# A decoder layer on eight cores: where two gate blocks come from, and where tile A's stages stand

## The chip, the cores and the metric

The kernel runs on one Trainium2 chip with all 8 NeuronCores. Each core has a TensorE (PE; PEld in a profile is its weight load), a VectorE (DVE), a ScalarE (ACT), a GpSimd (POOL) and a SyncE (SP), which here only starts transfers. The cores do not talk to each other. The metric is device time in microseconds of the slowest core. The kernel before takes 86.08 us, the median of 3 runs (85.97 to 86.75).

## The reference

Input x is 4 sequences of 512 rows by 128. One decoder layer is computed in float32, three blocks, each added to its input:

- Self attention with 16 heads of 8 columns on the layer norm of x. Scores are `relu(q k)` times a gate, `(1 + exp(v)) / (1 + exp(v - w R))`, R the distance of the two positions and w, v one number per head. So a gate depends on the head and on the distance alone; it is a sigmoid of `w R - v`, and the factor `1 + exp(v)` is put into q. Then a causal softmax, the product with the values, and an output projection.
- Cross attention with one head on 77 context rows: layer norm, scores, softmax, product, projection.
- A feed-forward block: layer norm, layer norm with scale and bias, a 128 by 128 product plus its own input (`xattn`), up to 512 columns with gelu, down to 128, one more product (`next`; the two are folded into one matrix `w2n`) and gelu. Which of 8 experts is used depends on the row block only.

## The kernel before, in words

**Tiles.** A sequence of 512 rows is 4 blocks of 128, and two cores share it. Each owns two blocks: tile A, the earlier, attends to two blocks of keys, and tile B, the later, to three (a block X is common). The sixteen heads are done in groups of four, as 4 "ax" units (0 to 3, tile A and block X: 2 blocks of scores per head) and 4 "b" units (4 to 7, tile B: 3 blocks per head).

**A unit.** TensorE makes the scores of a unit in banks 0 to 3 (`scores`, L890). VectorE multiplies by the gate with a running maximum (`gates`, L613: L627 in units 0 to 3, L637 in 4 to 7), which frees the banks, and subtracts the maximum (`shifts`, L643). TensorE transposes the result (`turn_unit`, L915: two or three turns of four transposes, the last with a causal mask added at L934). ScalarE takes the exponential of each turn (`prob`, L448). TensorE multiplies by the values (`values`, L939), ScalarE copies (`o_copy`), TensorE transposes back (`turn_context`), ScalarE saves (`ctx_save`). The products of unit u are made in TensorE's turn of unit u + 1, after the scores of unit u + 2.

**Gates.** Gates of far blocks come from a strip: ScalarE makes the sigmoids of all distances once (L398), SyncE writes them to HBM (L267) and reads them back along diagonals in eight transfers (L273). Near gates are made in place: for units 0 and 1 by ScalarE, one activation per head (`make_gate`, L402); for units 2 and 3 GpSimd first forms `w R - v` (`weigh_gate`, L332, four instructions a unit), and ScalarE takes the sigmoid of four heads at once (L432). GpSimd masks the diagonal block (L321).

**Tail.** After attention each tile runs through about thirty named stages (`STAGES`): context, attn_out, attn_stats, xnorm, xscore, xmax, xprob, xout, xout_stats, fnorm, flat, xattn, up, hidden, next, act, y and their transposes (`_turn`), copies (`_copy`) and reciprocal roots (`_rstd`, on GpSimd). Tile A's stages up to `xattn_copy` stand inside units 5 to 7 (`A_AT`: unit and place), the rest beside B's (`A_AFTER`); B's run after unit 7.

**Order.** Nothing is scheduled by a program: every engine runs its own list, written out by hand, in order, and waits on semaphores. `A_AT` and `A_AFTER` are read by all engines, so that moving a stage there moves it in five lists. In a unit the places are start, early, mid, late and end; on TensorE "start" is ahead of the next unit's scores, "early" behind the last unit's value products, "mid" and "late" behind the first and second turn. On VectorE "early" lies between gates and shifts. `keep_warm` (L832) multiplies the identity by itself into a bank nobody reads; `WARM_BEFORE` says where and how often. `bias_rows` (L979) puts the feed-forward bias into the banks that `up` adds to.

## Time and profile before

| | |
|---|---|
| time before, median of 3 | 86.08 us (85.97 to 86.75) |
| the profiled execution's own time | 85.31 us |
| its span, slowest core (core 3) | 83.5 us |
| spans of all cores | 81.2 to 83.5 us |
| busy in the span: PE, DVE, ACT, POOL | 64.5, 44.3, 34.1, 20.4 us |
| HBM traffic | 4.24 MB read, 0.16 MB written |

The profile is of one execution, on the slowest core. Times in its views are microseconds from the span's start. A timeline row gives start, duration, engine, line, operation, output <- inputs, shape and count, and in brackets how long the engine had been idle and what ended that. A row of a chain of waits gives start, duration and what ran or was waited for. Lines are those of the kernel before. PE's durations are modelled, since its products overlap; a float32 product shows as two rows or as one. The granted clock is a share of 2.4 GHz.

### The profile page before, as it was taken

What the parts mean: (1) busy time and instruction counts of PE and PEld (TensorE: products, weight loads), DVE (VectorE), ACT (ScalarE), POOL (GpSimd) and SP (SyncE); (2) the same over time, 40 slices, a digit from 0 to 9 for tenths busy, and PEclk for the clock granted to TensorE, in tenths of its full rate; (3) what the DMA queues carried; (4) which work ended last, traced back from release to release, by engine and by line L of the source; (5) the groups of instructions that cost most, each with busy time, mean ns of one, the idle gap of its engine ahead of it and who ended that gap; (6) DMA issues with size and microseconds to landing.
All of it is one profiled execution on the core that took longest, in us unless ns stands there. A gap on an engine that the chain in (4) does not pass through costs nothing.

```text
span 83.5 us, 1500 instructions; the slowest of 8 cores (81.2 to 83.5 us)
## 1 busy us (share of the span) xinstructions
PE 64.5 (77%) x526; PEld 49.5 (59%) x526; DVE 44.3 (53%) x196; ACT 34.1 (41%) x82; POOL 20.4 (24%) x42
## 2 busy tenths in 40 slices
PE   1999989950029999998695868489679977999970
PEld 1989757820028695965363446359456944798850
DVE  0294249996740199995659857970251433513000
ACT  1565880043964373748147147216410119001130
POOL 6371329999950000000202002300000200500000
PEclk9999999999555899999999999975985555555597
DMA  0969235898789100000000000000000000001001
GB/s 6 272 142 286 87 32 54 158 133 191 136 166 338 61 0 8 0 0 0 4 0 0 8 0 0 0 0 0 0 4 0 0 0 8 0 0 31 0 0 31
DMA packets 5823, 4.50 MB, mean 54 GB/s; under 512 B 564, under 2 KB 5428, under 8 KB 5816
## 3 DMA queue, kind: packets, MB, share of 16 engines
q1 hardware_dynamic: 5528, 4.22, 23.5%
q10 hardware_dynamic: 288, 0.18, 0.7%
q8 instruction: 4, 0.07, 0.3%
q14 instruction: 3, 0.02, 0.1%
HBM read 4.24 MB, written 0.16 MB: 53 GB/s over the span
## 4 chain that ended last, share of the span: by engine, by line
PE 62%; POOL 11%; ACT 9%; DVE 9%; issue 6%; DVEq 0%; POOLq 0%; ACTq 0%
PE bank L930 13%; PE bank L832 8%; POOL gate L337 7%; PE bank L1030 4%; PE bank L979 4%; PE bank L1040 4%; PE bank L951 3%; PE bank L911 3%; ACT probT L454 3%; DVE zbuf L637 3%; PE bank L886 2%; PE bank L956 2%; PE bank L934 2%; ACT L390 2%; PE bank L1013 1%
## 5 line engine op out<-in xcount | busy, mean ns | idle before, releaser
L930 PE MATMUL bank<-ident,zbuf 128*128 128x128 f32 x80 | 14.3, 317 | 0.6 <-DVE zbuf L655 0.3
L454 ACT ACTIVATE probT<-bank 128x512 f32<-128x512 f32 x20 | 11.8, 595 | 6.6 <-PE bank L930 4.8
L930 PEld LDWEIGHTS bank<-ident,zbuf 128*128 128x128 f32 x80 | 10.5, 159 | 3.5 <-issue 1.8
L627 DVE CUSTOM_DVE_ANT_0 zbuf<-bank,gate 128x128 f32<-128x128 f32 x32 | 7.1, 283 | 7.2 <-issue 5.1
L832 PE MATMUL bank<-ident 128*128 128x128 f32 x34 | 8.4, 408 | 1.7 <-POOL ident L289 1.7
L637 DVE CUSTOM_DVE_ANT_0 zbuf<-bank,gate,m_xb 128x384 f32<-128x384 f32 x16 | 8.9, 613 | 0.1
L832 PEld LDWEIGHTS bank<-ident 128*128 128x128 f32 x34 | 7.6, 314 | 1.7 <-POOL ident L289 1.7
L951 PE MATMUL bank<-probT,v_all 128*9 128x128 f32 x64 | 2.9, 307 | 5.6 <-ACT probT L454 5.6
L462 ACT COPY o_sb<-bank 128x256 f32<-128x256 f32 (+1 forms) x8 | 2.6, 320 | 9.1 <-PE bank L956 5.4
L337 POOL TENSOR_SCALAR gate<-range_ax,small,neg_v 128x256 f32<-128x256 f32 x8 | 6.2, 788 | 0.0
L650 DVE SCALAR_TENSOR_TENSOR zbuf<-zbuf,m_ax 128x512 f32<-128x512 f32 x8 | 5.8, 759 | 0.1
L951 PEld LDWEIGHTS bank<-probT,v_all 128*9 128x9 f32 x64 | 1.5, 96 | 7.1 <-ACT probT L454 5.8
L655 DVE TENSOR_SCALAR zbuf<-zbuf,m_b 128x384 f32<-128x384 f32 x16 | 5.6, 414 | 0.0
L367 POOL TENSOR_TENSOR t_rstd<-t_rstd,mhalf 128x1 f32<-128x1 f32 x2 | 1.1, 553 | 16.8 <-DVE t_rstd L707 16.8
L373 POOL TENSOR_TENSOR t_rstd<-t_rstd,mhalf 128x1 f32<-128x1 f32 x4 | 2.1, 552 | 12.5 <-DVE t_rstd L707 12.5
L432 ACT ACTIVATE gate<-gate 128x1024 f32<-128x1024 f32 x2 | 2.1, 1057 | 6.4 <-POOL gate L337 6.4
L390 ACT ACT_TABLE_LOAD x3 | 3.8, 1283 | 1.7 <-PEq L1158 1.7
L956 PE MATMUL bank<-probT,v_all 128*9 128x128 f32 x96 | 3.4, 273 | 1.5 <-ACT ctx_b L471 1.5
L362 POOL TENSOR_TENSOR part_a<-ctx_ax,factor 128x144 f32<-128x144 f32 x1 | 0.6, 612 | 15.7 <-ACT ctx_ax L467 15.7
L405 ACT ACTIVATE gate<-range_ax,neg_v,small 128x256 f32<-128x256 f32 x8 | 4.4, 594 | 0.0
L956 PEld LDWEIGHTS bank<-probT,v_all 128*9 128x9 f32 x96 | 2.3, 90 | 3.2 <-ACT probT L454 2.7
L1030 PE MATMUL bank<-xat,w 128*128 128x128 f32 x16 | 3.9, 425 | 0.1
(166 smaller groups left out, 119.4 us busy)
## 6 DMA issues: line engine op xcount, KB each, us to landing
gate<-strip_scratch SPq DMA_DIRECT2D x8, 256.0 KB, 9.5
w2T<-in_w2T SPq DMA_DIRECT2D x1, 512.0 KB, 6.7
w<-in_w SPq DMA_DIRECT2D x1, 512.0 KB, 8.5
side<-in_side SPq DMA_DIRECT2D x1, 384.0 KB, 6.2
wproj<-in_proj SPq DMA_DIRECT2D x1, 192.0 KB, 3.3
side<-in_side SPq DMA_DIRECT2D x1, 170.0 KB, 4.1
res<-in_rows ACTq DMA_DIRECT2D x1, 128.0 KB, 3.0
res<-in_rows SPq DMA_DIRECT2D x1, 128.0 KB, 2.8
```

The lines of the kernel that those rows point to most:

```text
L337: pool.tensor_scalar(gate[:, u, r, 0:2 * P], range_ax[:, :], small[:, SM_W + g:SM_W + g + 1], neg_v[:, g:g + 1], ALU.mult, ALU.add).then_i ...
L390: nc.scalar.activation(table_probe[:, :], ident[0:1, 0:1], func)
L454: nc.scalar.activation(probT[:, u % 2, k * 512:(k + 1) * 512], bank_of_turn(n), ACT.Exp).then_inc(exped, 1)
L627: last = dve.tensor_tensor_reduce(zbuf[:, u % ZBUFS, z:z + P], bank[:, r, k * P:(k + 1) * P], gate[:, u, r, ABOVE[k]][:, ::-1], 1.0, 0.0, ...
L637: last = dve.tensor_tensor_reduce(zbuf[:, u % ZBUFS, r * 3 * P:(r + 1) * 3 * P], bank[:, r, 0:3 * P], gate[:, i, r, P:4 * P][:, ::-1], 1.0 ...
L650: dve.scalar_tensor_tensor(out=z, in0=z, scalar=0.0, in1=top, op0=ALU.max, op1=ALU.subtract).then_inc(shifted, 1)
L655: dve.tensor_scalar(z, z, 0.0, m_b[:, r, u - G:u - G + 1], ALU.max, ALU.subtract).then_inc(shifted, 1)
L832: mm(bank[:, b, 0:P], ident[:, :], ident[:, :], start=True, stop=True)
L930: last = mm(bank_of_turn(n)[:, r * P:(r + 1) * P], zbuf[:, u % ZBUFS, at:at + P], ident[:, :], start=(r == 0), stop=(r == R - 1 and not di ...
L951: last = mm(bank[32 * r:32 * r + VW, O_BANK, k * P:(k + 1) * P], v_all[:, slot, G * r + i, :], probT[:, u % 2, k * 512 + r * P:k * 512 + ( ...
L956: last = mm(bank[32 * r:32 * r + VW, O_BANK, 0:P], v_all[:, k + 1, G * r + i, :], probT[:, u % 2, k * 512 + r * P:k * 512 + (r + 1) * P], ...
L1030: last = mm(b, w1[:, t * FF + c * P:t * FF + (c + 1) * P], xat[:, t, :], start=False, stop=(c == FC - 1), skip_group_check=True)
```

## The change

1. Unit 2's near gates are made by ScalarE alone, as those of units 0 and 1. Unit 3's near gates are read from the strip, which gets 48 more columns, by one more transfer ahead of the eight, into a tile of their own (`gate_near`); GpSimd masks the diagonal out of it. `weigh_gate` is gone.
2. ScalarE's four side copies (`xkey` and others) stand behind unit 0's exponentials, not ahead of the table for them.
3. `turn_context` on TensorE and `ctx_save` on ScalarE stand ahead of the third turn and third exponential of a b unit. A b unit's value products wait for each turn's exponential apart.
4. Tile A's stages are placed later: context at the end of unit 5, attn_out in unit 6, statistics to xmax in unit 7, and everything from xprob on beside B's stages. `xout_stats` is split in three (`xout_add`, `xout_bn`, `xout_stats`).
5. All four bias products stand ahead of unit 7's turns. `factors("b")` and `merge_b` are inside unit 7.
6. `WARM_BEFORE` has runs of five products at three places, 18 in all; before, 4.

```diff
-STRIP = 2 * WIN
+NEAR = 3 * P
+STRIP = 2 * WIN + NEAR
...
-    WEIGHED_UNITS = (2, 3)
+    ACT_UNITS = 3
...
-        A_AT = {"context": (5, "early"), "context_turn": (5, "early"), "context_copy": (5, "early"),
-                "attn_out": (5, "mid"), "attn_stats": (6, "start"), "attn_rstd": (6, "start"),
-                "xnorm": (6, "start"), "res1_copy": (6, "start"), "xnorm_turn": (6, "start"),
-                "xnorm_copy": (6, "start"), "xscore": (6, "start"), "xmax": (6, "early"), "xprob": (6, "early"),
-                "xrec": (6, "late"), "xprob_turn": (6, "early"), "xprob_copy": (6, "early"),
-                "xout": (6, "mid"), "xout_stats": (7, "start"), "xout_rstd": (7, "start"), "fnorm": (7, "early"),
-                "flat": (7, "early"), "fnorm_turn": (7, "early"), "fnorm_copy": (7, "early"),
-                "xattn": (7, "mid"), "xattn_copy": (7, "mid")}
-        A_AFTER = {"attn_out": ("up",), "xscore": ("hidden",), "xprob": (), "xout": ("next",),
-                   "fnorm_turn": ("act", "y")}
+        A_AT = {"context": (5, "late"), "context_turn": (6, "start"), "context_copy": (6, "start"),
+                "attn_out": (6, "early"), "attn_stats": (7, "early"), "attn_rstd": (7, "early"),
+                "xnorm": (7, "early"), "res1_copy": (7, "early"), "xnorm_turn": (7, "mid"),
+                "xnorm_copy": (7, "mid"), "xscore": (7, "late"), "xmax": (7, "end")}
+
+        A_AFTER = {"values": ("xprob", "xprob_turn"), "last_turn": ("xprob_copy", "xout"),
+                   "early_context": ("xrec", "xout_add"), "context": ("xout_bn",),
+                   "context_copy": ("xout_stats", "xout_rstd"), "xnorm_copy": ("fnorm", "flat"),
+                   "xscore": ("fnorm_turn", "fnorm_copy"), "xprob_turn": ("xattn",), "xprob": ("xattn_copy",),
+                   "xout": ("up", "hidden"), "xattn": ("next",), "xattn_copy": ("act", "y")}
...
-        WARM_BEFORE = {"xscore": (7, 1), "xprob_turn": (6, 1), "xattn": (7, 1), "up": (6, 1)}
+        WARM_BEFORE = {"attn_out": (5, 1), "xnorm_turn": (4, 5), "xscore": (6, 1), "xprob_turn": (4, 5),
+                       "fnorm_turn": (4, 5), "next": (4, 2)}
...
+            sp.dma_start(gate_near[:, :, :],
+                         bass.AP(tensor=strip_dram.tensor, offset=ACT_UNITS * R * STRIP + 2 * WIN,
+                                 ap=[[1, P], [STRIP, R], [1, 2 * P]])).then_inc(near_loaded, 16)
...
-                pool.wait_ge(gate_made, gates_before(u + 1))
-                pool.affine_select(out=gate[:, u, :, P:2 * P], in_=gate[:, u, :, P:2 * P], compare_op=ALU.is_ge,
+                if u < ACT_UNITS:
+                    pool.wait_ge(gate_made, R * (u + 1))
+                    diagonal = gate[:, u, :, P:2 * P]
+                else:
+                    pool.wait_ge(near_loaded, 16)
+                    diagonal = gate_near[:, :, 0:P]
+                pool.affine_select(out=gate[:, u, :, P:2 * P], in_=diagonal, compare_op=ALU.is_ge,
...
             mask_gate(1)
-            weigh_gate(2)
             mask_q(2)
-            weigh_gate(3)
             mask_q(3)
...
-            weighed_gate(2)
-            weighed_gate(3)
-
-            act.wait_ge(side_psum, 1)
...
+            for r in range(R):
+                make_gate(2, r)
             load_table(ACT.Exp)
...
+                if u >= 1:
+                    ctx_save(u - 1)
                 if not is_ax(u):
                     prob(u, 2)
-                if u >= 1:
-                    ctx_save(u - 1)
+                if u == 0:
+                    side_copies()
...
-                pe.wait_ge(exped, first_turn(u) + turns_of(u))
+                if is_ax(u):
+                    pe.wait_ge(exped, first_turn(u) + 2)
...
                 elif name == "xout":
                     pe.wait_ge(done["xprob_copy"][t], 1)
+                    if t == 1:
+                        pe.wait_ge(done["xattn_copy"][0], 1)
...
+                if u == UNITS - 1:
+                    pe.wait_ge(gated, UNITS)
+                    for t in range(2):
+                        for k in range(2):
+                            bias_rows(t, k)
                 turn_unit(u, 0)
```

How the change moves instructions is shown at three places. The first is ScalarE between unit 1's last near gate and unit 0's output copy: here `gate` are near gates, `probT` the exponentials, `xkey` to `attn_c` the side copies. Before:

```order
L405 ACTIVATE gate<-range_ax,neg_v,small 128x256
L432 ACTIVATE gate<-gate 128x4x256 x2
L441 COPY xkey<-bank 128x154
L442 COPY xval<-bank 77x128
L443 COPY out_b<-bank 2x128
L444 ACTIVATE attn_c<-bank,side 128x1
L390 ACT_TABLE_LOAD
L390 ACTIVATE table_probe<-ident 1x1
L454 ACTIVATE probT<-bank 128x512 x2
```

With the change (lines of the changed kernel):

```order
L406 ACTIVATE gate<-range_ax,neg_v,small 128x256 x5
L391 ACT_TABLE_LOAD
L391 ACTIVATE table_probe<-ident 1x1
L451 ACTIVATE probT<-bank 128x512 x2
L439 COPY xkey<-bank 128x154
L440 COPY xval<-bank 77x128
L441 COPY out_b<-bank 2x128
L442 ACTIVATE attn_c<-bank,side 128x1
```

Unit 2's four gates follow unit 1's last, unit 3's are gone from ScalarE, and table and exponentials stand ahead of the side copies.

The second is VectorE from the shifts of unit 6 to those of unit 7; `zbuf,m_b<-bank` are gates (four pairs of rows, of which the list shows each), `zbuf<-zbuf` the shifts. Before, A's residual sum and statistics of the second norm stand ahead of unit 7's gates:

```order
L655 TENSOR_SCALAR zbuf<-zbuf,m_b 128x384 x4
L766 RECIPROCAL xrec<-xsum 128x1
L775 SCALAR_TENSOR_TENSOR res<-bank,xrec,res 128x128
L701 BN_STATS t_stats<-res 128x6
L702 BN_AGGR t_mv<-t_stats 128x2
L705 TENSOR_SCALAR t_rstd<-t_mv 128x1
L707 TENSOR_SCALAR t_rstd<-t_mv 128x1
L637 ISA zbuf,m_b<-bank,gate,m_xb 128x384
L637 ISA m_b 128x1
```

With the change, from the last of unit 7's gates on:

```order
L648 ISA zbuf,m_b<-bank,gate,m_xb 128x384
L648 ISA m_b 128x1
L758 BN_STATS t_stats<-bank 128x6
L712 BN_AGGR t_mv<-t_stats 128x2
L717 TENSOR_SCALAR t_rstd<-t_mv 128x1
L761 TENSOR_SCALAR xnorm<-bank,t_mv 128x128
L666 TENSOR_SCALAR zbuf<-zbuf,m_b 128x384
L684 TENSOR_TENSOR below<-m_xb,m_b 128x16
L666 TENSOR_SCALAR zbuf<-zbuf,m_b 128x384 x3
```

Nothing of A stands between unit 6's shifts and unit 7's gates any more; the statistics of A's first norm, which stood ahead of unit 6's gates, now follow unit 7's, and `merge_b` (`below`) has moved in behind the first shift.

The third is TensorE around the last unit. `probT,v_all` are value products, `ident,zbuf` the turns, `row_sb 128x256` the bias products, `ident` alone warming products. Before, from the last value products:

```order
L956 MATMUL bank<-probT,v_all 9x128 x12
L968 MATMUL bank<-ident,o_sb 128x128
L972 MATMUL bank<-part_x,ident 128x4x9
L979 MATMUL bank<-row_sb 128x256 x2
L990 MATMUL bank<-ident,cnorm 128x128
L996 MATMUL bank<-res_bo,ident 128x128
L998 MATMUL bank<-side,cnormT 128x128
L1030 MATMUL bank<-xat,w 128x128 x4
L1003 MATMUL bank<-ident,xnorm 128x128
L832 MATMUL bank<-ident 128x128
L1006 MATMUL bank<-xkey,xnormT 128x77
```

With the change, from the value products of unit 6 to those of unit 7 and two rows on:

```order
L979 MATMUL bank<-probT,v_all 9x128 x12
L1002 MATMUL bank<-row_sb 128x256 x4
L951 MATMUL bank<-ident,zbuf 128x128 x4
L1026 MATMUL bank<-ident,xnorm 128x128
L951 MATMUL bank<-ident,zbuf 128x128 x4
L1029 MATMUL bank<-xkey,xnormT 128x77
L991 MATMUL bank<-ident,o_sb 128x128
L951 MATMUL bank<-ident,zbuf 128x128 x4
L955 MATMUL bank<-causal_b,ident_b 128x512
L979 MATMUL bank<-probT,v_all 9x128 x12
L1033 MATMUL bank<-ident,xprob 77x128
L991 MATMUL bank<-ident,o_sb 128x128
```

The bias products, all four, have moved ahead of unit 7's turns; A's `xnorm` transpose and score product stand between the turns, and A's `xprob` transpose is the first thing behind the last value products. B's transposes and its products behind it keep their order.

## Rows read from the trace of the kernel before

**Rows 1.** The page's first line: span of the profiled execution.

```profile
span 83.5 us, 1500 instructions; the slowest of 8 cores (81.2 to 83.5 us)
```

**Rows 2.** Chain of waits, 13 to 26 us: start, duration, engine, tile, line, count.

```profile
13.42 3.10 POOL gate L337 x4
...
17.08 3.10 POOL gate L337 x4
...
21.17 0.27 ACT xkey L441
...
21.92 1.28 ACT L390
...
23.42 0.96 ACT probT L454 x2
...
24.42 1.04 PE bank L951 x16
```

**Rows 3.** Timeline of the head, 12 to 32 us: start, duration, engine, line, operation.

```profile
12.10 0.61 ACT L405 ACTIVATE gate<-range_ax,neg_v,small 128x256 f32<-128x256 f32 x1
...
17.96 1.33 DVE L650 SCALAR_TENSOR_TENSOR zbuf<-zbuf,m_ax 128x512 f32<-128x512 f32 x2
...
18.07 0.73 PE L906 MATMUL bank<-kT,q_m 32*128 32x128 f32 x16 [0.97 <-DVE m_ax L627]
...
28.96 0.29 DVE L627 CUSTOM_DVE_ANT_0 zbuf<-bank,gate 128x128 f32<-128x128 f32 x1 [5.08 <-issue]
...
30.77 1.29 DVE L650 SCALAR_TENSOR_TENSOR zbuf<-zbuf,m_ax 128x512 f32<-128x512 f32 x2
```

**Rows 4.** Timeline, VectorE in units 4 to 7: first gates of each, A's statistics.

```profile
32.77 0.62 DVE L637 CUSTOM_DVE_ANT_0 zbuf<-bank,gate,m_xb 128x384 f32<-128x384 f32 x1
...
36.54 0.62 DVE L637 CUSTOM_DVE_ANT_0 zbuf<-bank,gate,m_xb 128x384 f32<-128x384 f32 x1
...
43.69 0.30 DVE L701 BATCH_NORM_STATS2 t_stats<-bank 128x6 f32<-128x128 f32 x1 [0.88 <-PE bank L998]
...
44.57 0.61 DVE L637 CUSTOM_DVE_ANT_0 zbuf<-bank,gate,m_xb 128x384 f32<-128x384 f32 x1
...
51.65 0.62 DVE L637 CUSTOM_DVE_ANT_0 zbuf<-bank,gate,m_xb 128x384 f32<-128x384 f32 x1
```

**Rows 5.** Timeline, prices: single products, last values, bias, groups, last three steps.

```profile
41.65 0.30 PE L990 MATMUL bank<-ident,cnorm 128*128 128x128 f32 x1 [0.77 <-DVE cnorm L735]
...
59.88 0.84 PE L956 MATMUL bank<-probT,v_all 128*9 128x128 f32 x24 [0.75 <-ACT ctx_b L471]
...
70.64 2.07 PE L979 MATMUL bank<-row_sb 4*128 4x256 f32 x4
...
73.07 2.08 PE L1040 MATMUL bank<-w2n,hid 128*128 128x128 f32 x8
...
79.68 1.16 PE L1040 MATMUL bank<-w2n,hid 128*128 128x128 f32 x8
80.88 0.28 ACT L504 ACTIVATE act_out<-bank 128x128 f32<-128x128 f32 x1 [1.12 <-PE bank L1040]
81.19 0.29 DVE L796 TENSOR_TENSOR y_out<-act_out,res 128x128 f32<-128x128 f32 x1 [3.97 <-ACT act_out L504]
```

**Rows 6.** Windows, core 3: stretch, busy PE, PEld, DVE, ACT, POOL, clock, DMA.

```profile
36.00:40.00 4.00, 3.75 (x45) 2.27 (x39) 2.88 (x11) 2.39 (x7) 0.14 (x1) 1.00 0.00 0
62.00:64.00 2.00, 2.00 (x8) 1.04 (x6) 0.38 (x2) 0.00 (x0) 0.00 (x0) 0.52 0.00 0
70.00:74.00 4.00, 4.00 (x12) 3.18 (x13) 1.73 (x7) 0.96 (x4) 1.06 (x2) 0.50 0.02 4
```

**Rows 7.** Windows, core 0, the same columns: a stretch of its tail.

```profile
68.00:70.00 2.00, 0.88 (x4) 0.59 (x4) 0.61 (x4) 1.82 (x4) 0.00 (x0) 0.97 0.04 8
```

**Rows 8.** One line's instructions, L273: the eight strip loads, issue and landing.

```profile
L273 SPq DMA_DIRECT2D gate<-strip_scratch x8: 382/801/2568, 9.9 to 17.8; - x8
...
DMA to landing us min/median/max: 6.7/9.5/11.1
```

More of the change, by code:

```diff
@@ L381, in _ @@
                 stage(name, 1)
+                for a_name in A_AFTER.get(name, ()):
+                    stage(a_name, 0)
         @block.scalar
@@ L542, in _, with beside @@
                     stage(name, 0)
-            factors("b")
+            def beside(step):
+                for name in A_AFTER.get(step, ()):
+                    stage(name, 0)
+            beside("values")
             o_copy(UNITS - 1)
-            stage("res1_copy", 1)
-            stage("xprob", 1)
-            load_table(ACT.Gelu)
-            for t in range(2):
-                stage("hidden", t)
-                stage("act", t)
+            beside("last_turn")
+            for name in STAGES:
+                stage(name, 1)
+                beside(name)
+                if name == "xprob":
+                    load_table(ACT.Gelu)
         @block.vector
@@ L1085, in _, with beside @@
                     stage(name, 0)
+            def beside(step):
+                for name in A_AFTER.get(step, ()):
+                    stage(name, 0)
             values(UNITS - 1)
-            pe.wait_ge(gated, UNITS)
+            beside("values")
             turn_context(UNITS - 1)
-            for k in range(2):
-                bias_rows(0, k)
+            beside("last_turn")
             for name in STAGES:
```

95 lines of the change are left out of this document (50 added, 45 removed).

## Prediction

> **What bounds the kernel now.** The page's first line gives a span of 83.5 us [rows 1]; where it goes I read from the chain of waits, then from the timeline, then from windows with the granted clock. The chain shows a stall in the head: GpSimd weighs the near gates of units 2 and 3 in two runs of four, 3.10 us each; ScalarE stands in order behind them, then makes four side copies from 21.17, then loads the exponential's table at 21.92, and the first probabilities come at 23.42, the first value products at 24.42 [rows 2]. TensorE had its scores of unit 2 done at 18.8 [rows 3] and had nothing to do from then on. VectorE starts the gates of unit 3 at 28.96, after 5.08 us of idling [rows 3].
>
> From there VectorE and TensorE hand each other one set of score banks. The timeline gives the pace: the gates of units 4 and 5 start at 32.77 and 36.54, 3.77 us apart, those of 6 and 7 only at 44.57 and 51.65 [rows 4]. The extra 7.6 us stand where tile A's stages sit directly behind what they wait for: A's statistics at 43.69, ahead of unit 6's gates in VectorE's queue, wait for an output that the turns of unit 5 delay, and so on in a ring.
>
> The last value product ends at 60.72, and y of tile B at 81.48 [rows 5]: 20.8 us of one tile's chain of small steps. There the granted clock is 0.52 and 0.50 of 2.4 GHz, the 1.2 GHz level [rows 6], while another core reads 0.97 in a part of its own tail [rows 7]. The profiled execution took 85.31 us, 1.8 more than its span, and is 0.77 under the median of 86.08. The sum is made against 85.31.
>
> **Head.** GpSimd loses eight weighings. ScalarE gains four gates of the form that takes 0.61 [rows 3]: from 12.71 to at most 15.2. The table follows; load and probe took 21.92 to 23.42, 1.5 us [rows 2], so ScalarE is ready at 16.7 for the first turn, whose data is there. Two probabilities at 0.48 [rows 2] are done by 18.2 at the latest. The side copies (0.75, from 21.17 to 21.92) run behind them, before the output copy needs ScalarE. TensorE passes from the scores (end 18.8) straight to the value products. VectorE's shifts of unit 1 end at 19.29; gates and shifts of a unit took 28.96 to 32.06, 3.1 us [rows 3], so unit 3's gates start at 22.4 where they started at 28.96: **6.6 us**, since VectorE has no further wait. Cover lost: the gates of unit 2 must be made by 19.3 and are at 15.2.
>
> The Trainium skill, "ScalarE: Activation LUTs", section "What ACT_TABLE_LOAD costs", counts about 1.28 us for the load and as much again for a drain, 2.66 in all. The 1.5 us above disagree. By the page the first value products would wait some 0.3 us and tile A's hidden layer 1.2 more, and the sum would be up to 1.5 us higher, within the forecast's own range below.
>
> The strip gets 48 more columns (too small to price: one ScalarE instruction, two small DMAs), and SyncE's queue one more load, 512 KB, ahead of the eight of 256 KB. No row has its landing. The eight land 6.7 to 11.1 us after issue, the first issued at 9.9 [rows 8]. Taken as slow as the slowest it lands at 21.2, before 22.4 (unit 3's near gates) and, with a mask of some 0.6, before the diagonal gates at 23.3. The eight behind it are issued about 1.1 us apart (9.9 to 17.8); one of double size shifts them by 2.3 or so: the first pair then lands by 24, needed at 26.2, the last by 31.2, needed at 38.8. I take zero; the lower end is zero too, the upper is a rival.
>
> **B units.** Unit 4's gates follow unit 3's by 3.81 as before: 26.2. Three steps of 3.77 follow, and between them A's context, now behind unit 5's shifts with its inputs long there: four VectorE instructions of about 0.3, 1.3 us with gaps, inherent work. Unit 7's gates start at 38.8 instead of 51.65. From there to the end of the last value products I walk 9.2 us (before: 9.07): gates 2.25; value products of unit 6, 1.25, which end after its last probability; four bias products, 2.0 (two pairs at half of 2.07, what a pair took at 1.2 GHz [rows 5]); turns with A's two products between them, 2.3; the wait for A's copy behind a probability, 0.5; the last probability and the rest 0.9. A's statistics (0.88 from 43.69 to 44.57 [rows 4]) and the shifts run under the bias products. End: 48.0 instead of 60.72, of which **6.1 us** come from this stretch. Bounds: with no wait of A's removed, 0; with the bias products wholly in TensorE's idle time, 8.
>
> **Tail.** B's chain gains A's last steps: xprob to xattn in the gaps, up, hidden and next as before. At 2.4 GHz I count on B's path nine single products at 0.30 (2.7), three groups of four (up B, next A ahead of it, next B) at 1.13 (3.4), some twenty steps of VectorE and ScalarE at 0.29 (5.8), half a microsecond on GpSimd, A's pieces that stand in order ahead of B's (the residual 0.35, flat 0.3, two products 0.45 and their copy 0.37: 1.5), two more products 0.4, and 25 handoffs at about 0.04 (1.0), the distance between the rows of product, activation and sum at the end [rows 5]: **15.3 us**. At 1.2 GHz a group takes 2.08 for 1.16 [rows 5]: +2.9 on the groups, +1.6 on the singles, +1.2 on three pairs, and the runs of five warming products, 1.1 each at the upper level and hidden under statistics and softmax, stick out by 4.0: **25.0 us**. These are the ends. Before, the tail was at the lower level for most of its length. Now the bias products, at 2.07 us a pair there [rows 5], have left it and the warming runs are in; but it opens, as before, behind the last value products, where the level fell. I take a third of the way, 18.5, so **2.2 us** gained: the place is nearer to the upper level's row, since another core got it back in the tail [rows 7].
>
> **Sum.** 6.6 + 6.1 + 2.2 = 14.9: 85.31 - 14.9 = 70.4 in the profiled base, 71.2 from the median. Forecast **70.8 us**.
>
> **Rivals.**
> 1. The clock stays at 2.4 GHz through the tail: 48.0 + 15.3 + 2.0 (store) + 1.8 = 67.1. For: denser work. Against: the fall right behind the last values before.
> 2. The tail runs at 1.2 GHz throughout: 48.0 + 25.0 + 3.8 = 76.8. For: [rows 6]. Against: [rows 7].
> 3. The shift of A's stages does not remove the waits, it moves them: context and statistics still meet an input that is late. Then only head and tail gain: 85.31 - 8.8 = 76.5. Against: by the walk A's context inputs are there 1.1 us before VectorE reaches it, its output 1.6 us before the statistics.
> 4. The strip load is late: its place at the head of the queue and its twice larger pieces are seen in no row. Each microsecond past 22.4 costs one; at 25.4 the time is 73.8.
> 5. Slower than before: the lower clock holds not only in the tail but in the units. From 36 to 40 TensorE is busy 3.75 of 4.00 us at 1.00 [rows 6]; at 1.8 times as long a unit takes 6.7 in place of 3.77, some 20 us over seven units, and with rival 2 the time is 97. It passes 85.3 when three of the seven units run so. What speaks for it: the turns, most of a unit's products, are transposes. Against: the same turns ran at 1.00 in that row, with TensorE as busy as I expect it now. The Trainium skill, "TensorE: Matmul & The Clock Gate", Part 4, holds that the full clock does not engage for transposes; the row at 36 to 40 disagrees.
>
> **Chances.** Forecast 0.45 (its own range 68 to 73.5); upper-level tail 0.17; lower-level tail 0.20; waits only moved 0.08; strip late 0.05; lower clock in the units 0.03; gains and losses that cancel 0.02. The range 66.5 to 77.5 leaves out the far ends of rivals 1, 2 and 3 and the last two. A difference under 1% can't be told from none here. All cases but the last two are faster by more: faster 0.95, within 1% 0.02, slower 0.03.
>
> **What would show it.** ScalarE's last sigmoid near 15, the first value products near 18.7, no idling of 5 us on VectorE: head right. Unit 3's near gates waiting for a DMA: rival 4. Gates of units 4 to 7 at 26, 30, 35 and 39: b units right; gates of 6 or 7 over 6 us behind their forerunners: rival 3. Last value products near 48. The granted clock from 48 on decides between forecast, 1 and 2; of unit 1 to 7 on, rival 5. A tail over 25 us at the upper level would mean that I missed a queue: most likely A's residual sum on VectorE, or B's second output product, which waits for A's copy out of the same bank.

## The result, and the profile after

The changed kernel takes **72.91 us**, the median of 4 runs (71.72 to 74.2), beside 86.03 for the kernel before: a ratio of 0.838, 95% interval 0.825 to 0.851. Forecast were 70.8 us and 66.5 to 77.5. A second comparison (below) gave 72.15 us and 0.842 (0.824 to 0.860). The executions of a kernel fall into a faster and a slower state: medians and their ranges are of all of them, while ratios, intervals and the differences between kernels below are of the faster ones alone. The profiled execution took 74.2 us, the longest of the four: its core 2 started late and fell to the lower clock twice. I read core 2 for what set that execution's end, and others for what is usual.

The page of after, with [rows 1] for its first line:

```profile
span 72.5 us, 1555 instructions; the slowest of 8 cores (68.7 to 72.5 us)
...
PE 61.6 (85%) x556; PEld 48.8 (67%) x556; DVE 44.1 (61%) x196; ACT 33.8 (47%) x84; POOL 13.9 (19%) x34
...
PEclk9999999999999999999999999965995599999997
```

The span is 11.0 us shorter, VectorE as busy as before, TensorE 2.9 us less (64.5 before, in the table of before) although the warming runs add 15 products (`WARM_BEFORE` has 19 now, not the 18 that the list of changes gives). Ahead of the last y the granted clock has only two short falls left, in slices 27 and 28 and in 31 and 32.

**Head.** The chain of waits of core 2 (start, duration, what, line, count):

```profile
1.70 5.17 DMA side<-in_side
6.91 0.71 PE bank L878 x2
...
10.27 0.89 PE bank L865 x2
...
14.16 0.76 PE bank L927 x16
```

and the timeline of core 0's TensorE:

```profile
6.24 0.45 PE L878 MATMUL bank<-side 128*128 128x77 f32 x2 [0.45 <-DMA side<-in_side]
...
8.16 0.67 PE L865 MATMUL bank<-normT,wproj 128*128 128x256 f32 x2
...
11.11 0.73 PE L927 MATMUL bank<-kT,q_m 32*128 32x128 f32 x16 [0.40 <-issue]
```

L927 is the first unit's scores. Core 2 starts them 3.05 us later than core 0: its context load lands 0.7 later, and then every product of the head takes longer (0.89 on the chain where core 0 has 0.67). Four of eight cores start at 13.0 to 14.2, the others at 11.1 to 12.0. In the profile of before it was one of eight (12.9).

Behind the first scores the head runs nearly as forecast. VectorE of core 2, first gates of units 3, 4 and 6, which answer to [rows 3, 4]:

```profile
25.36 0.28 DVE L638 CUSTOM_DVE_ANT_0 zbuf<-bank,gate_near 128x128 f32<-128x128 f32 x1
...
29.16 0.62 DVE L648 CUSTOM_DVE_ANT_0 zbuf<-bank,gate,m_xb 128x384 f32<-128x384 f32 x1
...
37.77 0.61 DVE L648 CUSTOM_DVE_ANT_0 zbuf<-bank,gate,m_xb 128x384 f32<-128x384 f32 x1
```

Unit 3's gates start 11.2 us behind the first scores; before it was 17.5 (28.96 against 11.47 on core 3). The table load, on ScalarE of core 2:

```profile
17.38 1.28 ACT L391 ACT_TABLE_LOAD   x1
...
18.67 0.20 ACT L391 ACTIVATE table_probe<-ident 1x1 f32<-1x1 f32 x1
...
19.18 1.25 ACT L451 ACTIVATE probT<-bank 128x512 f32<-128x512 f32 x2 [0.30 <-PE bank L951]
```

Load and probe take 1.49 us and the probabilities then wait for TensorE. The Trainium skill, "ScalarE: Activation LUTs", section "What ACT_TABLE_LOAD costs", counts a drain besides, 2.66 us in all; this trace disagrees again.

**Units.** On core 2 units 4 to 7 start at 29.16, 32.76, 37.77 and 41.35: steps of 3.60, 5.01 and 3.58. The step with A's context is 1.4 longer, and nothing else of A's delays gates. (On core 0 TensorE stood still for 1.16 us at 26.3; the trace names no cause, and it makes the 17.2 in the table below.)

**Unit 7 to the last values**: 11.0 us on core 2, 9.9 on core 3, 10.9 to 11.2 on six others. Chain of waits, core 3:

```profile
42.25 0.61 ACT probT L451
...
43.81 0.61 ACT probT L451
...
44.46 0.41 PE bank L979 x8
44.86 1.92 PE bank L1002 x8
46.78 0.60 PE bank L951 x4
```

L1002 are the four bias products: 1.92 us on the chain, nothing else beside them. What makes the other cores 1.1 us slower shows in windows (length, busy us and count of each engine, then the granted clock), core 2, then core 3:

```profile
46.00:48.00 2.00, 2.00 (x11) 1.54 (x10) 0.00 (x0) 0.00 (x0) 0.00 (x0) 0.90 0.00 0
48.00:50.00 2.00, 2.00 (x11) 1.72 (x10) 0.02 (x1) 1.46 (x4) 0.00 (x0) 0.50 0.00 0
50.00:52.00 2.00, 1.87 (x26) 1.07 (x28) 1.75 (x9) 0.88 (x3) 0.00 (x0) 0.74 0.00 0
```

```profile
46.00:48.00 2.00, 1.92 (x13) 1.31 (x11) 0.00 (x0) 0.59 (x2) 0.00 (x0) 1.00 0.00 0
48.00:50.00 2.00, 1.68 (x24) 1.16 (x24) 1.07 (x4) 1.39 (x6) 0.00 (x0) 1.00 0.00 0
```

On core 2, as on six others, the level falls to 1.2 GHz behind the bias products, 0.2 to 1.9 us after their end, though TensorE was busy without a pause.

**Tail.** From the last values to y of B: 16.9 to 17.0 us on seven cores, 18.2 on core 2, which fell once more at 54 to 58; before 18.6 to 20.8.

### The profile page after: what moved, and what is told of

Its sections match the earlier page's. It is cut to its first block, busy times and chain, and to the rows that moved or that the text cites. A ratio compares the mean times of both kernels' runs of the same rounds, so it can differ in the third digit from the quotient of the medians.

```text
span 72.5 us, 1555 instructions; the slowest of 8 cores (68.7 to 72.5 us)
## 1 busy us (share of the span) xinstructions
PE 61.6 (85%) x556; PEld 48.8 (67%) x556; DVE 44.1 (61%) x196; ACT 33.8 (47%) x84; POOL 13.9 (19%) x34
## 4 chain that ended last, share of the span: by engine, by line
PE 44%; DVE 34%; DMA 7%; issue 6%; ACT 4%; SPq 1%; POOL 1%; POOLq 1%; DVEq 0%
DVE zbuf L648 9%; DVE zbuf L638 9%; PE bank L853 8%; DMA side<-in_side 7%; PE bank L951 5%; DVE zbuf L661 5%; DVE zbuf L666 3%; PE bank L1065 3%; PE bank L1002 3%; ACT probT L451 3%; PE bank L979 2%; PE bank L927 2%; PE bank L865 2%; PE bank L1029 1%; PE bank L932 1%
## 5 line engine op out<-in xcount | busy, mean ns | idle before, releaser
L451 ACT ACTIVATE probT<-bank 128x512 f32<-128x512 f32 x20 | 11.7, 596 | 6.8 <-PE bank L951 4.6
L853 PE MATMUL bank<-ident 128*128 128x128 f32 x64 | 12.8, 365 | 1.7 <-POOL ident L293 1.7
L853 PEld LDWEIGHTS bank<-ident 128*128 128x128 f32 x64 | 11.9, 275 | 1.7 <-POOL ident L293 1.7
L951 PE MATMUL bank<-ident,zbuf 128*128 128x128 f32 x80 | 12.6, 298 | 0.3
L406 ACT ACTIVATE gate<-range_ax,neg_v,small 128x256 f32<-128x256 f32 x12 | 6.3, 593 | 0.0
L372 POOL TENSOR_TENSOR t_rstd<-t_rstd,mhalf 128x1 f32<-128x1 f32 x4 | 2.1, 552 | 16.5 <-DVE t_rstd L717 16.5
L927 PE MATMUL bank<-kT,q_m 32*128 32x128 f32 x64 | 2.9, 294 | 2.0 <-DVE m_ax L638 1.7
L932 PE MATMUL bank<-kT,q_m 32*128 32x384 f32 x32 | 3.7, 533 | 1.0 <-DVE m_b L648 1.0
L927 PEld LDWEIGHTS bank<-kT,q_m 32*128 32x128 f32 x64 | 2.2, 185 | 3.0 <-issue 3.0
L979 PE MATMUL bank<-probT,v_all 128*9 128x128 f32 x96 | 3.7, 274 | 0.3
L979 PEld LDWEIGHTS bank<-probT,v_all 128*9 128x9 f32 x96 | 2.0, 90 | 2.8 <-issue 1.6
L955 PE MATMUL bank<-causal_b,ident_b 128*128 128x512 bf16 x8 | 3.2, 396 | 0.0
```

Source lines behind the costliest of these rows:

```text
L406: nc.scalar.activation(gate[:, u, r, 0:2 * P], range_ax[:, :], ACT.Sigmoid, bias=neg_v[:, g:g + 1], scale=small[:, SM_W + g:SM_W + g + 1]) ...
L451: nc.scalar.activation(probT[:, u % 2, k * 512:(k + 1) * 512], bank_of_turn(n), ACT.Exp).then_inc(exped, 1)
L853: mm(bank[:, b, 0:P], ident[:, :], ident[:, :], start=True, stop=True)
L927: last = mm(bank[:, r, k * P:(k + 1) * P], q_m[rows_of[r], i, k * P:(k + 1) * P], kT[rows_of[r], k * P:(k + 1) * P], start=True, stop=True)
L932: last = mm(bank[:, r, 0:3 * P], q_m[rows_of[r], i, 2 * P:3 * P], kT[rows_of[r], P:4 * P], start=True, stop=True)
L951: last = mm(bank_of_turn(n)[:, r * P:(r + 1) * P], zbuf[:, u % ZBUFS, at:at + P], ident[:, :], start=(r == 0), stop=(r == R - 1 and not di ...
```

## Experiments

All spans in this table are from the profiles, in us, smallest to largest of the eight cores. "3 to 7" is from unit 3's first gates to unit 7's, "7 to values" from there to the end of the last value products, "tail" from there to y of B. Ratios are to the kernel before on the same chip, with 95% intervals; two are of the medians and have none.

| kernel | median us | ratio | 3 to 7 | 7 to values | tail |
|---|---|---|---|---|---|
| before | 86.03 | 1 | 22.7-23.7 | 7.7-9.3 | 18.6-20.8 |
| the change | 72.91 | 0.838 (0.825-0.851) | 16.0-17.2 | 9.9-11.2 | 16.9-18.2 |
| the change again | 72.15 | 0.842 (0.824-0.860) | 16.0 | 9.9-11.1 | 16.9-18.2 |
| 1 head alone | 77.79 | 0.907 (of medians) | 22.4-22.9 | 7.7-8.9 | 17.3-18.8 |
| 2 A's old places | 76.27 | 0.878 (0.871-0.885) | 21.5-22.6 | 9.4-11.0 | 16.0 |
| 3 no runs of five | 76.27 | 0.890 (0.884-0.896) | 16.0 | 9.9-11.2 | 20.3-22.3 |
| 4 bias in the tail | 73.53 | 0.849 (0.841-0.858) | 16.0 | 8.1-8.2 | 19.1-21.7 |
| 5 bias spread | 78.32 | 0.913 (of medians) | 16.0-16.1 | 8.1 | 17.2-26.3 |
| 6 head's order | 71.59 | 0.837 (0.824-0.849) | 16.0-16.5 | 9.9-11.1 | 16.9-18.2 |
| 7 tail's queues | 72.54 | 0.844 (0.829-0.859) | 16.0 | 9.9-11.1 | 16.9 |
| 8 padded, unit 7 | 71.47 | 0.836 (0.830-0.842) | 16.0 | 9.7 | 16.9-18.2 |
| 9 padded, tail | 70.26 | 0.820 (0.811-0.830) | 16.0-17.1 | 8.1-8.2 | 16.9-18.2 |
| 10 all | 67.88 | 0.793 (0.786-0.800) | 16.0 | 8.1 | 16.0 |
| 11 old bias places | 71.51 | 0.833 (0.829-0.836) | 16.0 | 8.1 | 17.9-19.5 |

**1. The head alone**, put into the kernel before (parts 1 and 2 of the change, no others).

```diff
-            weighed_gate(2)
-            weighed_gate(3)
...
+            for r in range(R):
+                make_gate(2, r)
             load_table(ACT.Exp)
```

> The kernel before with the head of the change alone: unit 2's gates by sigmoids, unit 3's near ones from the strip, the side copies behind the first unit's probabilities. Theory (the head's term stands by itself, all later waits shift with it): gates of unit 3 11.3 us behind the first scores in place of 17.5, last y 6.2 to 6.6 us earlier, 79.4 to 79.8 us. Rival (the gain is lost before the end, because the eight strip loads or tile A's waits hold the b units): under 3 us gained, over 83. The first scores start at 10.7 to 12.9 in the profile of before, at 11.1 to 14.2 in that of the change: if the longer strip or small is the cause, they start at 11.1 to 14.2 here too; if it was that one execution, at 10.7 to 12.9.

Gates of unit 3 stand 11.2 to 11.6 us behind the first scores. Before, it was 17.5 on core 3, from which the forecast was made, and 17.3 to 18.1 on the eight cores: the head is worth 6.0 to 6.3 us against core 3, and 6.8 between the medians of the cores (18.0 and 11.2). The later stretch is as before (22.4 to 22.9), so nothing behind the head takes any back. The time fell by 7.7, 1.1 more than the forecast's term. The tail, which this kernel leaves as it was, is shorter too: 17.3 to 18.8 where it took 18.6 to 20.8. Why the level is lower for less of it here was not found. Two of eight cores were late.

**2. Tile A's stages at their old places**, but for A's hidden layer, which stands behind `xprob` of B, not `xscore`.

```diff
-        A_AT = {"context": (5, "late"), "context_turn": (6, "start"), ...
+        A_AT = {"context": (5, "early"), "context_turn": (5, "early"), ...
```

> The changed kernel with tile A's stages back at the places they have before, directly behind their inputs; head, bias products ahead of the last turns and warming runs as in the change. Theory (the places remove some 6.6 us of waits between the gates of unit 5 and those of unit 7, and B's chain pays back about 1.5 us of it for A's pieces that it then has to pass): gates 5 to 7 take 15 us again in place of 8.6, the time is 4.5 to 6 us longer, 77.4 to 78.9. Rival (the waits came from the late head and are gone with it): gates 5 to 7 under 10 us, 72 to 73.5 us.

VectorE of core 3 shows the wait that answers to [rows 4] back, with an early head:

```profile
36.19 0.30 DVE L758 BATCH_NORM_STATS2 t_stats<-bank 128x6 f32<-128x128 f32 x1 [0.88 <-PE bank L1021]
...
37.07 0.61 DVE L648 CUSTOM_DVE_ANT_0 zbuf<-bank,gate,m_xb 128x384 f32<-128x384 f32 x1
...
44.15 0.62 DVE L648 CUSTOM_DVE_ANT_0 zbuf<-bank,gate,m_xb 128x384 f32<-128x384 f32 x1
```

So the rival falls: the waits are of the places, 5.5 us or more between units 3 and 7. But the time rose by 3.1 to 3.4, under the 4.5 expected: 1.5 us come back before the last values and 0.9 in the tail (16.0 on all cores), where fewer of A's steps are then left beside B's. Of the 5.5 us that the new places save, 2.4 are paid back behind them.

**3. No runs of five.**

```diff
-        WARM_BEFORE = {"attn_out": (5, 1), "xnorm_turn": (4, 5), "xscore": (6, 1), "xprob_turn": (4, 5),
-                       "fnorm_turn": (4, 5), "next": (4, 2)}
+        WARM_BEFORE = {"attn_out": (5, 1), "xscore": (6, 1), "next": (4, 2)}
```

> The changed kernel without its three runs of five warming products; the single ones stay. Theory (the runs hold the 2.4 GHz level in the tail): the granted clock in the tail falls to 0.5 on most cores and the three groups, the singles and the pairs take up to 5.7 us more, 75 to 78.6 us. Rival (the denser tail holds the level by itself): granted clock over 0.9 in the last 15 us, 72.4 to 73 us, since the chain of waits has these runs within 0.1 us of what they hide under.

Windows of core 3:

```profile
54.00:56.00 2.00, 1.78 (x6) 1.22 (x6) 1.09 (x5) 0.31 (x2) 0.49 (x1) 0.50 0.00 0
56.00:58.00 2.00, 1.00 (x5) 1.04 (x5) 0.78 (x4) 0.67 (x3) 0.00 (x0) 0.50 0.00 0
```

The change shows 1.00 there on this core. The tail is 3.4 us longer or more on every core. The runs hold the upper level and are worth 4.1 to 4.4 us.

**4. Bias products in the tail**, two in place of each of the first two runs of five.

```diff
-        WARM_BEFORE = {"attn_out": (5, 1), "xnorm_turn": (4, 5), "xscore": (6, 1), "xprob_turn": (4, 5),
+        WARM_BEFORE = {"attn_out": (5, 1), "xscore": (6, 1),
...
+        BIAS_BEFORE = {"xnorm_turn": 0, "xprob_turn": 1}
...
-                if u == UNITS - 1:
-                    pe.wait_ge(gated, UNITS)
-                    for t in range(2): ...
```

> The changed kernel with its four bias products in the tail, two in place of each of the first two runs of five warming products, in place of ahead of unit 7's turns. Theory (in unit 7 they stand open: the chain has 1.92 us of them behind the last value products of unit 6, when the first shift of unit 7 is done; in the tail they cover the same gap as the warming runs, 1.0 for 1.28 us): 1.9 us less, 71.0 us. Rival one (the shifts of unit 7 would hold the turns anyway): under 0.5 us gained, 72.4 to 72.9. Rival two (products of four rows do not hold the clock as the warming ones do, or are what lets it fall at 48): the granted clock tells, in the tail up to 5.7 us longer, in unit 7 no dip to 0.5.

The first half holds: from unit 7 to the last values 8.1 us, on all cores, with no fall there. The second rival holds as well: the tail is 2.2 us longer at the least. Core 0, the two products in a timeline row (four passes), then windows:

```profile
49.91 1.88 PE L1004 MATMUL bank<-row_sb 4*128 4x256 f32 x4
```

```profile
50.00:52.00 2.00, 2.00 (x6) 1.16 (x7) 0.89 (x4) 0.27 (x1) 1.38 (x3) 0.53 0.00 0
52.00:54.00 2.00, 2.00 (x7) 1.43 (x7) 1.33 (x5) 0.28 (x2) 0.00 (x0) 0.50 0.00 0
```

All eight cores fall in the tail now, for 6.9 us or more. That the four rows do it is not shown by this run, which has also lost ten warming products: on cores 0, 2 and 7 the level falls between 0.3 us ahead of the first bias product's start and 0.2 us behind it (on core 0 at 50.1), on the other five 1.1 to 2.9 us behind it.

**5. Bias products spread**, one ahead of B's context turn and one ahead of each run, which are cut to three.

```diff
-                       "fnorm_turn": (4, 5), "next": (4, 2)}
...
+                       "fnorm_turn": (4, 3), "next": (4, 2)}
+        BIAS_BEFORE = {"context_turn": (0, 0), "xnorm_turn": (0, 1), "xprob_turn": (1, 0), "fnorm_turn": (1, 1)}
...
```

> The changed kernel with its four bias products in the tail, one ahead of B's context turn, one ahead of each run of warming products, and these cut from five products to three. From gates of unit 7 to the end of the last values 8.1 us as with all four in the tail, in place of 9.9 to 11.2. Theory (the warming products hold the tail at the upper level, and the bias products don't): with three of five left the level holds, tail 16.9 to 17.5, 2 to 3 us less than the change, ratio 0.81 to 0.82. Rival (three are too few among products of four rows): granted clock 0.5 in the tail, tail over 19 us, ratio 0.84 to 0.85.

Both happened, on different cores: on 0, 3, 4 and 6 a tail of 17.2, on 1, 2, 5 and 7 one of 22.9 to 26.3. Core 0, then core 7:

```profile
52.00:54.00 2.00, 1.84 (x14) 1.41 (x12) 1.29 (x7) 0.27 (x1) 1.09 (x3) 1.00 0.00 0
```

```profile
52.00:54.00 2.00, 2.00 (x9) 1.50 (x9) 1.02 (x4) 0.06 (x1) 0.00 (x0) 0.50 0.00 0
```

The same program holds the level on one core and loses it on another, and the slowest core sets the time.

**6. The head's order** (the late start).

```diff
-    WARM = {"start": 9, "turn": 2}
+    WARM = {"start": 13, "turn": 2}
...
+            turn_rows(0)
             context_products()
-            keep_warm(3, WARM["turn"])
-            turn_rows(0)
```

> The changed kernel as it is, beside the three others on one chip, for differences of a few tenths and for a second look at the start of the scores. Same ratio as in its first comparison, 0.825 to 0.851. Theory (whether a core starts its scores near 11.5 or 2 us later is decided by the landing of the small and side loads, core by core): other cores are late this time, 1 to 4 of the 8. Rival (the longer strip makes particular cores late): cores 1, 2, 3 and 6 again.

> The changed kernel with 13 warming products at the start in place of 9, and the context products behind the first turns of the rows in place of ahead of them. Theory (late cores are late because TensorE idles for a late side load, and then runs the head at the lower level): late cores start their scores at most 1 us behind the early ones, in place of 2.2, and the time is 1 to 1.5 us less, ratio 0.82 to 0.83. Rival (on a late core the small load, which the norms stand behind on VectorE, is as late): 0 to 0.5 us less, ratio 0.835 to 0.84.

In the change's second profile cores 2 and 7 were late (13.0 and 13.2); in the first it was 1, 2, 3 and 6, so only core 2 was late in both. With the new order no core was: 10.2 to 11.6. Core 2's TensorE:

```profile
7.64 0.34 PE L878 MATMUL bank<-side 128*128 128x77 f32 x2
...
8.53 0.60 PE L865 MATMUL bank<-normT,wproj 128*128 128x256 f32 x2
...
11.40 0.73 PE L927 MATMUL bank<-kT,q_m 32*128 32x128 f32 x16 [0.40 <-issue]
```

The time fell by 0.4 to 0.5 only, its interval overlaps the change's: in the profile core 2's tail had a fall of its own (18.2), so the slowest core was set by that. Over the eleven profiles with the change's strip and the old order of the head, 32 of 88 cores were late (first scores behind 12.5), against 1 of 8 in that of before; whether the longer small load plays a part is left open. What the late cores share is slow products, more than a late load: on 31 of the 32 the first of the two products at L865 (the change's line) takes 0.50 us or more, some 0.67 on most, and on no early core over 0.46. On nine of them the trace shows the granted clock at 0.50 for a part of the head, on the others it reads 1.00. Waiting alone does not separate them: cores 4, 5 and 7 of the change's first profile idled 1.2 to 1.6 us for the context load, longer than core 2 with its 1.02, and that product took 0.46 or less on them.

**7. The tail's queues.**

```diff
-                   "early_context": ("xrec", "xout_add"), "context": ("xout_bn",),
+                   "early_context": ("xrec",), "context": ("xout_add", "xout_bn"),
...
-                   "xout": ("up", "hidden"), "xattn": ("next",), "xattn_copy": ("act", "y")}
+                   "xout": ("up", "hidden"), "up": ("next",), "hidden": ("act", "y")}
...
-        B_BANK = {..., "xout": 7,
+        B_BANK = {..., "xout": 5,
```

> The changed kernel with three orders of the tail turned: A's residual sum behind B's context on VectorE, B's second output product in a bank of its own (no wait for A's copy), A's next product behind B's up products. Theory (each stands on the chain of waits: 0.5 us of A's sum ahead of B's context, 0.55 of idle TensorE, 0.3 net for A's next): 1.0 to 1.4 us less, tail 15.5 to 15.9 on cores that keep the upper level, ratio 0.82 to 0.825. Rival (GpSimd's roots and the warming runs are next and hold the same places): under 0.4 us less, ratio 0.834 to 0.838. Rival two (gaps move and the level falls): tail over 18 us.

Nothing gained: a tail of 16.9 on all cores. In the change B's second output product waits 0.55 us for A's copy, and A's next product stands ahead of B's up products (core 2):

```profile
61.62 0.46 PE L1038 MATMUL bank<-xval,xprobT 77*128 77x128 f32 x2 [0.55 <-ACT xat L484]
...
65.90 1.16 PE L1065 MATMUL bank<-w2n,hid 128*128 128x128 f32 x8
66.89 1.06 PE L1055 MATMUL bank<-xat,w 128*128 128x128 f32 x8
```

In experiment 7 (core 5; L1053 is up of B, the two L1063 are next of A and of B):

```profile
59.97 1.13 PE L1053 MATMUL bank<-xat,w 128*128 128x128 f32 x8 [0.54 <-DVE xat L808]
...
61.44 1.16 PE L1063 MATMUL bank<-w2n,hid 128*128 128x128 f32 x8
62.43 0.61 PE L853 MATMUL bank<-ident 128*128 128x128 f32 x4
...
63.39 1.16 PE L1063 MATMUL bank<-w2n,hid 128*128 128x128 f32 x8
```

Up of B starts 11.7 us behind the last values where core 4 of the change has 13.26, and the products of next of B 15.1 behind them in both: A's next and the warming pair, now between, take the whole gain. Two of the three orders bring B's products forward, and the third takes that back.

**8. Padded bias products at the change's place**: the same four products over 128 rows, 124 of them zero.

```diff
+            link(pool.memset(bias_pad[:, :], 0.0))
...
+            pool.tensor_copy(bias_pad[0:FC, :], row_sb[:, 0:2 * P + FC * P]).then_inc(bias_padded, 1)
...
-                mm(b, b1_rows[t], chunk_sel[:, half], start=True, ...
+                mm(b, bias_pad[:, t * P:(t + 1) * P], bias_pad[:, 2 * P + half.start:2 * P + half.stop], start=True, ...
```

> The changed kernel with the four bias products at their place ahead of unit 7's turns, but over 128 rows, of which 124 are zero, in place of over four; GpSimd builds the padded operand after its masks. Same number of columns, same values. Theory (it is the four-row products, busy 1.92 us, that the clock falls behind): no granted clock under 0.9 in the 8 us behind them on any core, where the change has a dip to 0.5 on 6 of 8; from gates of unit 7 to the end of the last values about 9.9 us on all cores, 1.0 to 1.3 less on most, ratio 0.825 to 0.83. Rival (it is the place, any wait there lets it fall): dips as before on 5 or more cores, ratio 0.838 to 0.842.

Core 0, the products and the windows behind them:

```profile
42.79 1.99 PE L1008 MATMUL bank<-bias_pad 128*128 128x256 f32 x8
```

```profile
46.00:48.00 2.00, 1.76 (x24) 1.16 (x24) 1.19 (x5) 1.39 (x5) 0.00 (x0) 1.00 0.00 0
48.00:50.00 2.00, 1.49 (x14) 0.85 (x14) 0.98 (x8) 0.88 (x5) 0.00 (x0) 1.00 0.04 12
```

They take the same 1.99 us as the four-row ones. The Trainium skill, "TensorE: Matmul & The Clock Gate", section "Why this matters for your kernels", says of a product over 32 rows that it takes as long as one over 128; four rows against 128 agree here. From unit 7 to the last values it is 9.7 us on all eight cores, and none of them falls there. Cores 3 and 6 fell later, at 50 to 54, some 6 us behind the padded products and 2 to 3 behind the last values, as core 2 of the change did beside its first fall; so the strict form of the theory (no fall within 8 us on any core) did not hold. All executions taken together agree: a core's mean granted clock is under 0.98 in 6 of 32 cases here (four executions of eight cores), in 59 of 72 for the change. The ratio is 0.836 where 0.825 to 0.83 was expected; building the padded operand delays unit 3's gates by up to 1.3 us (see experiment 10).

**9. Padded bias products in the tail**, two and one warming product in place of each of the first two runs.

```diff
-        WARM_BEFORE = {"attn_out": (5, 1), "xnorm_turn": (4, 5), "xscore": (6, 1), "xprob_turn": (4, 5),
+        BIAS_BEFORE = {"xnorm_turn": 0, "xprob_turn": 1}
+        WARM_BEFORE = {"attn_out": (5, 1), "xnorm_turn": (4, 1), "xscore": (6, 1), "xprob_turn": (4, 1),
...
```

> The padded bias products in the tail, two and one warming product in place of each of the first two runs of five. The same places with four-row products gave 8.1 us from gates of unit 7 to the end of the last values and then a tail of 20.4 at the lower level. Theory (rows decide, not busy time): level held, 8.1 and 17 us, 2.5 us less than the change, ratio 0.81 to 0.815. Rival (the tail needs the runs of warming products as such): granted clock 0.5 in the tail on most cores, ratio 0.845 to 0.855.

Tail 16.9 on six cores, 18.1 and 18.2 on two, whose level fell ahead of the first padded product; experiment 4 had 19.1 to 21.7 with four rows at the same places, but also one warming product less at each. The gain over the change is 1.5 to 1.9 us. The ratio is 0.82 where 0.81 to 0.815 was expected; five cores were late here.

**10. All of it**: 9 and 6 together, and of 7 the two orders that brought B's products forward, with A's statistics behind B's and no warming ahead of the last product.

```diff
-                   "early_context": ("xrec", "xout_add"), "context": ("xout_bn",),
-                   "context_copy": ("xout_stats", "xout_rstd"), ...
+                   "early_context": ("xrec",), "context_copy": ("xout_add",),
+                   "xnorm": ("xout_bn", "xout_stats", "xout_rstd"), ...
...
-                       "fnorm_turn": (4, 5), "next": (4, 2)}
+                       "fnorm_turn": (4, 5)}
```

> The padded bias products in the tail, the head's order with 13 warming products and the context products behind the first turns, and the tail's queues turned where the trace showed a gain: A's residual sum behind B's context copy, its statistics behind B's, B's second output product in a bank of its own, no warming ahead of the last product, but A's next product at the change's place, since behind the up products it took the 0.75 us back that the rest had given. Theory (the three gains add): 8.1 us, then a tail of 15.5 to 16, no late start, slowest core's y at 63.5 to 65, ratio 0.78 to 0.80. Rival (the level falls in the thinner tail on some cores, and the slowest of eight sets the time): ratio 0.82 to 0.86, with tails over 18 us on those cores alone.

**67.88 us**, 0.793 of before and 3.8 to 4.2 under the change. Every core takes 8.1 us to the last values and 16.0 from there, none is late, and no granted clock falls before the core's last y. The page, and VectorE's shifts of unit 1 on core 3:

```profile
span 66.3 us, 1525 instructions; the slowest of 8 cores (64.1 to 66.3 us)
...
PEclk9999999999999999999999999999999999999999
```

```profile
18.62 2.69 DVE L667 SCALAR_TENSOR_TENSOR zbuf<-zbuf,m_ax 128x512 f32<-128x512 f32 x2
```

The pair takes 2.69 us, for 1.33 in [rows 3], beside GpSimd's copy into the padded operand and the sums that the copy has pushed behind itself. Unit 3's gates stand 11.5 to 12.6 us behind the first scores, for 11.2 on most cores of the change: 0.3 to 1.4 us that another place for the copy might save. What each of the parts of this experiment gives by itself was not measured.

**11. The four-row bias products at their old places**, with the runs of five kept.

```diff
-                if u == UNITS - 1:
-                    pe.wait_ge(gated, UNITS)
-                    for t in range(2): ...
...
             beside("last_turn")
+            for k in range(2):
+                bias_rows(0, k)
...
+                if name == "xout":
+                    for k in range(2):
+                        bias_rows(1, k)
```

> The changed kernel with its four-row bias products back at the places they have before, two behind the last turn of unit 7's output, two behind B's second output product; all runs of five warming products stay. The one part of the change not yet undone by itself. From gates of unit 7 to the end of the last values 8.1 us, as in the two others without them there. Theory (the level falls behind four-row products, and in the tail that costs most): granted clock 0.5 over several us of the tail on half of the cores or more, tails of 18.5 to 22 us there, ratio 0.84 to 0.87: the part of the change that moved them is worth nothing to 2 us. Rival (the five-product runs hold the level whatever stands between): tails of 17.5 to 18.5 on all cores, ratio 0.82 to 0.83: the place ahead of unit 7 loses 1 to 1.5 us.

Between the two: three cores keep the level (17.9), five fall once for some 3 us (19.1 to 19.5). What the place ahead of unit 7 saves in the tail (1.0 to 2.6 us against 16.9) it costs ahead of the last values (1.7 to 3.0). A ratio of 0.833 against 0.838 and 0.842: this part of the change gains nothing, and more likely loses some half a microsecond; the intervals of the ratios overlap. One part was undone by no run of its own: part 3, the order inside the b units, with `factors("b")` and `merge_b` in unit 7.

## Why the prediction came out as it did

The time lies in the range, 2.1 us above the forecast (1.35 in the second comparison). On core 2 y of B ends at 70.54 where the forecast has 66.5 (48.0 + 18.5). Of these 4.0 us the start makes 2.7, the head 0.3 and the walk from unit 7 to the last values 1.8; the b units' gates give 0.4 back and the tail 0.3. Step by step:

- **Head, -6.6.** Right in mechanism, 6.0 to 6.3 in size against core 3 (experiment 1, and gates against scores in the change). The difference lies in VectorE's first shifts, unit 0's, which took 2.06 for 1.58 beside GpSimd's masks. The strip's load cost nothing: issued at 10.5 on core 2, landed 6.1 us later at 16.6; GpSimd's mask takes it at 18.2, VectorE at 25.36. Rival 4 falls.
- **Not in the sum: when the head starts.** The forecast took core 3 of before, first scores at 11.5, as the starting point. The time is that of the slowest of eight cores, and in every profile with the longer strip and the old order two to five cores start about 2 us later. On an early core the gates stand where they were forecast (core 7: 22.99, 26.8, 30.4, 35.4, 39.0 against 22.4, 26.2, 30, 35, 38.8). That its y does too (66.75 against 66.5) is luck: the walk to its last values is 1.7 longer than forecast, its tail 1.6 shorter. The late start is most of the miss; in the second profile it makes 1.7 of 1.8 us to the last y, on core 7.
- **B units.** The gates: 16.0 from unit 3 to unit 7 against 16.4 forecast, so rival 3 falls (experiment 2 puts the waits back). The walk from unit 7 to the last values was mis-sized: 9.2 forecast, 9.9 at the upper level and 10.9 to 11.2 on most cores. Of this, 0.6 is at the front: I ended unit 6's value products 3.5 us after unit 7's first gates, and its last probability lets them end at 4.1 (40.73 to 44.86 on core 3). Another 1.1 is the clock, which the walk held at the upper level. I took 9.2 to be what the stretch had cost before, 9.07; but on core 3 of before the level was down from 55.2 to 58.7, and on core 1, where it was up, the stretch took 7.7. I counted the four bias products as 2.0 us and did not set them against the level: they stand bare, 1.7 by experiment 4 (9.9 to 8.1), and the fall comes behind them.
- **Tail, 18.5.** 16.9 on a core that keeps the level: the sum at 2.4 GHz (15.3) was 1.6 too low. 20.3 to 22.3 without the runs, at the lower level for most of it. The third of the way that I added for the clock covers the difference by luck, not by its reason. Two of the queues that I named as suspects are there (0.5 us of A's sum and 0.55 of B's output product), but taking them away gained nothing with A's next product behind B's up products (experiment 7). With it left ahead of them the tail is 16.0 (experiment 10), where two more changes have a share that was not measured.
- **The clock.** I wrote that the tail opens "behind the last value products, where the level fell", and took it for a help that the bias products had left the tail. [rows 5, 6] allowed the other reading, since the two bias products of tile A stand between the last values and the fall. For unit 7 the runs decide it: in five profiles with the four-row products there (the change twice, experiments 3, 6 and 7) the level fell between those products and the last values on 28 of 40 cores, and with 128 rows at the same place, in the same 1.99 us, on none of eight (experiment 8). For the tail it is likely, not shown, since experiments 4 and 9 differ in warming products too. Against these being the whole of it: experiment 11 keeps all 19 of them with four-row products, and a core's mean granted clock is under 0.98 in 28 of 32 cases; experiment 9, with 128 rows and eight fewer, has 5 of 32. Why the rows matter no run shows. Nor are they the only thing: experiment 1 fell at 50 to 54 on five cores, ahead of its bias products, the kernel before between 47.8 and 61.7 on every core, ahead of its own, and two of eight cores fell in experiments 8 and 9.
- **Rival 5** (lower level in the units): the clock reads 1.00 in units 1 to 6 on every core, with turns that are transposes, as the rows before had it. The Trainium skill, "TensorE: Matmul & The Clock Gate", Part 4, holds that the full clock does not engage for transposes; this trace disagrees.

## What to carry to other kernels

Forecast the slowest core, not the one in the profile: look at how the same mark scatters over the cores before taking a start as given. When products are moved, ask what the granted clock does behind them, not only how long they take; here four products of 2 us cost 1.1 us more behind them on most cores, and zero rows took that away. A stage moved off a waiting engine's queue pays part of its gain back where it goes: here 2.4 of 5.5 us.

## What the runs showed of the hardware

- Four products of four rows and four of 128 rows, of the same columns, both take 1.99 us. In unit 7 the granted clock fell to 0.50 behind the former, within 2 us of their end, on seven of eight cores (five in the second profile), and behind the latter on none before the last values (experiment 8).
- On a late core the head's products take up to 1.6 times as long (1.10 for 0.67, the first pair of L865 in the timelines of cores 2 and 0 of the change), while the granted clock reads 1.00 throughout. In other profiles nine late cores show it at 0.50 there, with the same 1.10 (core 0 of experiment 1).
- VectorE's shifts of a pair took 1.29 us alone, 2.06 beside GpSimd's masks and 2.69 beside its copy and the sums behind that.
- In one execution of one program four cores kept the level through the tail and four lost it, for 13 us or more (experiment 5).
